# Weighed values of attention divided on VectorE by 32x32 squares, without turns on TensorE

**Profile.** How to read it: one execution, slowest core, us unless ns; L and a number is a source line. 1 busy time by engine, 2 the same in 40 slices (tenths; PEclk the granted TensorE clock), 3 DMA queues, 4 the chain that set the end, 5 groups by cost and what they waited for, 6 DMA issues and landing times.

```text
span 676.9 us, 16763 instructions
## 1 busy us (share of the span) xinstructions
PE 648.3 (96%) x5376; PEld 551.1 (81%) x5376; DVE 387.5 (57%) x1052; ACT 448.5 (66%) x956; POOL 247.4 (37%) x265
## 2 busy tenths in 40 slices
PE   8689999999999999999999999999999999999984
PEld 8578788888888788888888898888888788888763
DVE  4567666767667653535262626262625776777644
ACT  4357877778787865747474746565656777877652
POOL 4427526443354534141313422222313544563100
PEclk9979999999999999999999999999999999999998
DMA  4746655457686772424242626252524577564210
GB/s 135 198 134 199 194 146 164 134 157 192 182 236 183 193 178 79 129 85 125 76 136 71 167 73 151 86 154 69 157 77 138 136 192 194 166 159 143 73 50 32
DMA packets 94517, 93.82 MB, mean 139 GB/s; under 512 B 17440, under 2 KB 84384, under 8 KB 94448
## 3 DMA queue, kind: packets, MB, share of 16 engines
q1 hardware_dynamic: 90848, 87.21, 45.7%
q10 hardware_dynamic: 2736, 3.34, 1.8%
q0 software_dynamic: 864, 2.40, 1.2%
HBM read 28.69 MB, written 6.29 MB: 52 GB/s over the span
## 4 chain that ended last, share of the span: by engine, by line
PE 76%; issue 6%; DVE 5%; DMA 5%; ACT 4%; SPq 2%; ACTq 1%; POOL 0%; DVEq 0%; POOLq 0%
PE ps_s L548 13%; PE ps_o L613 12%; PE ps_t L594 10%; PE ps_d L679 8%; PE ps_d L668 8%; PE ps_a L494 6%; PE ps_d L642 4%; PE ps_o L494 4%; PE ps_t L589 3%; DMA stack<-stack 2%; PE ps_d L632 2%; PE ps_d L649 2%; DVE ps_s L858 1%; SPq L393 1%; ACT v_c L1127 1%
## 5 line engine op out<-in xcount | busy, mean ns | idle before, releaser
L1138 ACT ACTIVATE probs<-ps_t 128x512 f32<-128x512 f32 x384 | 227.4, 598 | 142.6 <-PE ps_t L594 139.0
L852 DVE TENSOR_REDUCE mx<-ps_s 128x2 f32<-128x512 f32 x288 | 194.9, 689 | 166.8 <-PE ps_s L548 164.5
L548 PE MATMUL ps_s<-stack 96*128 96x256 f32 x576 | 131.3, 311 | 6.7 <-DVE mx L858 3.0
L594 PE MATMUL ps_t<-stack 100*128 100x256 f32 x576 | 116.4, 284 | 1.3 <-ACT probs L1138 1.3
L858 DVE CUSTOM_DVE_ANT_0 ps_s<-ps_s,bias 128x256 f32<-128x256 f32 x192 | 78.1, 448 | 56.0 <-PE ps_s L548 55.1
L548 PEld LDWEIGHTS ps_s<-stack 96*128 96x128 f32 x576 | 91.8, 192 | 15.0 <-DVE mx L858 6.9
L613 PE MATMUL ps_o<-probs,v_c 128*32 128x256 f32 x1520 | 92.0, 382 | 0.5 <-ACT kf L1061 0.5
L594 PEld LDWEIGHTS ps_t<-stack 100*128 100x128 f32 x576 | 89.1, 190 | 3.3 <-ACT probs L1138 2.4
L1308 POOL TENSOR_TENSOR q_parts<-qf,q_parts 128x512 fp32r<-128x512 f32 x23 | 29.2, 1270 | 142.8 <-ACT q_parts L1087 142.8
L1341 POOL COPY bias_c<-bias_a 128x512 bf16<-128x512 bf16 x24 | 14.6, 609 | 159.8 <-issue 97.9
L613 PEld LDWEIGHTS ps_o<-probs,v_c 128*32 128x32 f32 x1520 | 44.6, 109 | 31.2 <-issue 0.7
(11 more groups left out here) (140 smaller groups left out, 1049.9 us busy)
## 6 DMA issues: line engine op xcount, KB each, us to landing
stack<-q_parts SPq DMA_DIRECT2D x144, 128.0 KB, 2.8
stack<-k_parts SPq DMA_DIRECT2D x144, 128.0 KB, 2.6
stack<-stack SPq DMA_DIRECT2D x96, 192.0 KB, 3.4
x_wait<-res SPq DMA_DIRECT2D x16, 256.0 KB, 2.3
xq<-x_wait SPq DMA_DIRECT2D x16, 256.0 KB, 3.2
xkv<-in_ctx SPq DMA_DIRECT2D x16, 256.0 KB, 3.9
res<-x_wait SPq DMA_DIRECT2D x16, 256.0 KB, 2.8
raw<-in_mask SPq DMA_DIRECT2D x16, 256.0 KB, 4.7
```

Of the source, the lines that this page charges most:

```text
L548: last = mm(ps_s[slot % 2][:, q * TOKENS:(q + 1) * TOKENS], q_stack[j][b.p][0:STACK_ROWS, slab, q * P:(q + 1) * P], k_stack[0:STACK_ROWS], ...
L594: last = mm(ps_t[slot % 2][:, k * TOKENS:(k + 1) * TOKENS], k_stack[0:MAX_ROWS, k * P:(k + 1) * P], q_stack[j][c.p][0:MAX_ROWS, slab, :], ...
L852: nc.vector.tensor_reduce(mx[b.p][:, :, place[0], place[1], place[2]], ps_s[slot % 2][:].rearrange("p (t q) -> p t q", t=HALVES), AXIS.X, ...
L1138: nc.scalar.activation(probs[:, probs_at(block_of(slot), slot % BLOCK_SLOTS)], ps_t[slot % 2][:], ACT.Exp, scale=SCALE).then_inc(exp_done, 1)
```

**Timings so far.**

- time, median of 3 runs: 679.63 us
- the profiled execution's own time: 678.76 us
- its span in the trace: 676.9 us, granted TensorE clock 0.989
- TensorE busy: 648.3 us, 96%
- VectorE busy: 387.5 us, 57%
- ScalarE busy: 448.5 us, 66%
- GpSimd busy: 247.4 us, 37%
- VectorE, ScalarE, TensorE busy in 200 to 250 us (stages 0 and 1 meet): 32.84, 39.43, 49.53 us
- the same in 300 to 350 us (stage 1): 24.54, 31.59, 49.86 us

**Computes.**

```python
scores = jnp.where(mask, jnp.einsum('bhqd,bhkd->bhqk', q, k) / sqrt(dk), -1e9)
prob = softmax(scores, axis=-1)
out = jnp.einsum('bhqk,bhkd->bhqd', prob, v)              # the weighed values
out = out.transpose(0, 2, 1, 3).reshape(b, lq, d)
x = x + (out @ Wo + bo)                                   # stages 0 and 1
x = x + (relu(x @ W1 + b1) @ W2 + b2)                     # after stage 1
x = layernorm(out @ Wo + x) * gamma + beta                # stage 2
```

**Patch.** Both blocks of weighed values are turned on VectorE by 32x32 squares straight from `ps_o` (block 0 in slot 12 of its own step, block 1 in slot 1 of the next); VectorE takes the reciprocals, multiplies, and turns the result back by 32x32 squares into SBUF (block 0 in slot 0, block 1 in slot 2). ScalarE adds the bias from there in slots 1 and 5. The eight and the four transposes of a unit on TensorE and the two copies of `ps_o` on ScalarE are gone; the last unit keeps its own path. The order of the features changes, and the rows of the output weights with it. The q projection goes from slot 4 to 2, that of k from 5 to 4, the copy of v from 1 to 0, the output projection of stage 0 from 7 to 6.

```diff
 AT = {
-    "pe_turn_sums": (3, 3), "dve_normalise": (3, 3), "pe_turn_ctx": (6, 5, 5), "act_take_ctx": (6, 5, 5),
-    "pe_project_out": ((7, 7), (6, 6), (6, 6)), "dve_residual": (8, 7), "dve_norm": 7, "pool_rstd": 9,
+    "dve_turn_weighed": (12, 1), "dve_divide": (0, 2), "act_take_ctx": (1, 5),
+    "pe_project_out": (6, 6), "dve_residual": 7, "dve_norm": 7, "pool_rstd": 9,
     "dve_centre": 11, "dve_norm_out": (14, 15), "pe_hidden": (9, 10, 10, 11), "act_relu": (9, 10, 10, 11),
     "pe_ffn_out": (12, 13, 14, 14), "dve_ffn_residual": (14, 15),
     "act_max_hi": (8, 0), "dve_max_lo": (9, 1), "pe_turn_max": (10, 3), "act_take_max": (10, 3),
-    "pe_weigh": (8, 0), "act_take_sums": (11, 1),
+    "pe_weigh": (8, 0), 
     "pool_bias": 1, "pool_hand_over": 14, "pool_bias_t": 14, "pe_count": 3, "dve_some": 3,
-    "pe_q": (4, 4), "dve_take_q": 4, "act_part_q": 5, "pool_lo_q": 6, "pe_k": (5, 5), "act_take_k": 6, "act_part_k": (7, 6, 6), "pool_lo_k": 8,
+    "pe_q": (2, 2), "dve_take_q": 4, "act_part_q": 5, "pool_lo_q": 6, "pe_k": (4, 4), "act_take_k": 6, "act_part_k": (7, 6, 6), "pool_lo_k": 8,
     "pe_fill_v": (4, 5), "act_load_ffn": 14, "act_last_sums": 9, "pe_last_residual": 9, "pe_last_sums": 12, "dve_last_normalise": 12, "pe_last_ctx": 13, "pe_last_weigh": 12,
-    "act_k_first": (13, 4), "act_turn_joint": (2, 8), "pe_v": ((12, 14), (12, 13), (12, 14)), "act_take_v": 1, "act_x_hi": 14, "pool_x_lo": 14,
+    "act_k_first": (13, 4), "act_turn_joint": (2, 8), "pe_v": ((12, 14), (12, 13), (12, 14)), "act_take_v": 0, "act_x_hi": 14, "pool_x_lo": 14,
 }
...
-            def turn_sums(d, q):
-
-                if q == 0:
-                    reached(pe, sums_out, d, 2, 2)
-                    reached(pe, d_done, d, 1, 1, back=1)
-                for g in range(GROUPS):
-                    last = nc.tensor.transpose(ps_d[q][:, g * P:(g + 1) * P], sums[:, g, q * P:(q + 1) * P], ident[:])
-                last.then_inc(sums_turned, 1)
-
-            def turn_ctx(d):
-                reached(pe, normed, d, 2, 2)
-                for f in range(HALVES):
-                    for q in range(HALVES):
-                        last = nc.tensor.transpose(ps_d[0][:, f * TOKENS + q * P:f * TOKENS + (q + 1) * P],
-                                                   ctx_tok[:, q, f * P:(f + 1) * P], ident[:])
-                last.then_inc(ctx_turned, 1)
-
             def project_out(d, m):
                 if m == 0:
                     reached(pe, ctx_out, d, HALVES, HALVES)
+                    reached(pe, d_done, d, 1, 1, back=1)
...
-            def normalise(d, q):
-                reached(dve, sums_turned, d, HALVES, q + 1)
-                reached(dve, normed, d, 2, 2, back=1)
-                nc.vector.reciprocal(rcp[:, q], ps_d[q][:].rearrange("p (s c) -> p s c", c=32)[:, :, HEAD]
-                                     ).then_inc(rcp_set, 1)
-                reached(dve, ctx_turned, d, 1, 1, back=1)
-                reached(dve, rcp_set, d, 2, q + 1)
-                of = ps_d[q][:].rearrange("p (s c) -> p s c", c=32)[:, :, 0:HEAD]
-                to = ctx_tok[:, q].rearrange("p (s r) -> p s r", r=HEAD)
-                nc.vector.tensor_tensor(to, of, rcp[:, q, :, None].broadcast_to([P, HEADS, HEAD]),
-                                        ALU.mult).then_inc(normed, 1)
+            def weighed_at(unit, j):
+
+                return sums[:, 0:2].rearrange("p s q -> p (s q)") if j == 0 and in_sbuf(unit) else ps_d[0][:]
+
+            def turn_weighed(c, j):
+
+
+                reached(dve, pv_mm, c, BLOCKS, j + 1)
+                if j == 0:
+                    reached(dve, normed, c, BLOCKS, BLOCKS, back=1)
+                else:
+                    reached(dve, normed, c, BLOCKS, 1)
+                    reached(dve, d_done, c, 1, 1, back=1)
+                nc.vector.transpose(weighed_at(c, j), ps_o[:]).then_inc(sums_out, 1)
+
+            def divide(d, j):
+
+
+                reached(dve, sums_out, d, BLOCKS, j + 1)
+                of = weighed_at(d, j).rearrange("p (g c f) -> p g c f", g=2, f=32)
+                by = rcp[:, j].rearrange("p (g c) -> p g c", g=2)
+                nc.vector.reciprocal(by, of[:, :, :, HEAD]).then_inc(rcp_set, 1)
+                reached(dve, d_done, d, 1, 1, back=1)
+                reached(dve, rcp_set, d, BLOCKS, j + 1)
+                divided = ps_d[1][:, j * TOKENS:(j + 1) * TOKENS]
+                nc.vector.tensor_tensor(divided.rearrange("p (c g f) -> p g c f", g=2, f=HEAD), of[:, :, :, 0:HEAD],
+                                        by[:, :, :, None].broadcast_to([P, 2, TOKENS // 32, HEAD]), ALU.mult).then_inc(normed, 1)
+                reached(dve, normed, d, BLOCKS, j + 1)
+                reached(dve, ctx_out, d, HALVES, j + 1, back=1)
+                nc.vector.transpose(sums[:, 2 + j], divided).then_inc(ctx_turned, 1)
...
-                    for q in range(HALVES):
-                        if d.valid and k == AT["dve_normalise"][q]:
-                            normalise(d, q)
+                    for j, of in ((0, c), (1, d)):
+                        if of.valid and not is_last(of) and k == AT["dve_turn_weighed"][j]:
+                            turn_weighed(of, j)
                     if a.valid and k == (0 if filling else AT["dve_take_q"]):
                         take_q(a)
                         if a.u_min == 0:
                             rest_of_first(e, a)
+                    if d.valid and d.stage < 2 and k == AT["dve_residual"]:
+                        residual(d)
                     if b.valid:
                         row_max(b, k)
-                    if d.valid and d.stage < 2 and k == AT["dve_residual"][d.stage]:
-                        residual(d)
+                    for j in range(BLOCKS):
+                        if d.valid and k == AT["dve_divide"][j]:
+                            divide(d, j)
...
-            def take_sums(c, half):
-                reached(act, pv_mm, c, BLOCKS, half + 1)
-                if half == 0:
-                    reached(act, sums_turned, c, HALVES, HALVES, back=1)
-                nc.scalar.copy(sums[:, 2 * half:2 * half + 2],
-                               ps_o[:].rearrange("p (g q) -> p g q", g=2)).then_inc(sums_out, 1)
-
-            def take_ctx(d):
-                reached(act, ctx_turned, d, 1, 1)
-                reached(act, o_mm, d, 1, 1, back=1)
-                for f in range(HALVES):
-                    nc.scalar.activation(ctx_feat[:, f], ps_d[0][:, f * TOKENS:(f + 1) * TOKENS], ACT.Identity,
-                                         bias=col(d.stage, "v")[:, f:f + 1]).then_inc(ctx_out, 1)
+            def take_sums(c):
+                reached(act, pv_mm, c, BLOCKS, 1)
+                nc.scalar.copy(sums[:, 0:2], ps_o[:].rearrange("p (g q) -> p g q", g=2)).then_inc(sums_out, 1)
+
+            def take_ctx(d, f):
+                if f == 0:
+                    reached(act, o_mm, d, 1, 1, back=1)
+                    reached(act, d_done, d, 1, 1, back=1)
+                reached(act, ctx_turned, d, HALVES, f + 1)
+                nc.scalar.activation(ctx_feat[:, f], sums[:, 2 + f], ACT.Identity,
+                                     bias=col(d.stage, "v")[:, f:f + 1]).then_inc(ctx_out, 1)
...
+    turned = np.concatenate([np.arange(HEAD) + HEAD * head_of(j * BLOCK_SLOTS + g * 4 + i)
+                             for j in range(BLOCKS) for i in range(4) for g in range(2)])
     stacked = np.arange(WIDTH).reshape(BLOCKS, 2, BLOCK_PAIRS, HEAD).transpose(0, 1, 3, 2).reshape(-1)
     order = {"q": stacked, "k": stacked, "v": by_slot, "o": np.arange(WIDTH)}
...
-            ins[f"w{c}{s}"] = w[by_slot] if c == "o" else w[:, order[c]]
+            ins[f"w{c}{s}"] = w[turned] if c == "o" else w[:, order[c]]
```

More of the change, by code:

```diff
@@ L92, in __init__, with in_sbuf @@
         self.batch = self.u - BATCH * self.stage
+def in_sbuf(unit):
+    return unit.stage == 1 or unit.u_min == 2 * BATCH
 def reached(eng, sem, unit, per, count, back=0):
@@ L134, in work @@
                 has_stage = ahead in STAGED and 0 <= u < UNITS
-                out.append((u // BATCH if has_stage else 0 <= u < UNITS, u >= 2))
+                out.append((u // BATCH if has_stage else 0 <= u < UNITS, u >= 2, ahead == -2 and u == 2 * BATCH))
         return out
@@ L308, in build @@
         m_turned, s_mm, t_mm, pv_mm = sem("m_turned"), sem("s_mm"), sem("t_mm"), sem("pv_mm")
-        sums_turned, ctx_turned, o_mm = sem("sums_turned"), sem("ctx_turned"), sem("o_mm")
+        ctx_turned, o_mm = sem("ctx_turned"), sem("o_mm")
         hid_mm, ffn_mm = sem("hid_mm"), sem("ffn_mm")
@@ L757, in step @@
                             project_v(a, m)
-                    if d.valid and k == AT["pe_turn_ctx"][d.stage]:
-                        turn_ctx(d)
                     if a.valid and not filling and k == AT["pe_count"]:
@@ L764, in step @@
                             turn_max(of, j, a)
-                    for q in range(HALVES):
```

(30 more changed lines are left out.)

**After the run.** The edit cost 5.9% of the run time.

The changed kernel takes 719.51 us (median of 4 runs, 718.62 to 720.38) against 679.52 us before: ratio 1.0588, 95% interval 1.0565 to 1.0612. It is 40.0 us slower.

The account below looks back on a forecast made before the run. The prediction took TensorE, busy 96% of the span, to bound the kernel: 679.6 us less 31 us of removed transposes plus 4 us of new waits gave about 653 us, range 644 to 666.

Parts of the forecast that it names:

- saves 31 us: TensorE, transposes removed: first weight load to next work, together 1.35 us a unit, 31 us over 23 units.
- with the q projection now in slot 2, TensorE has work of its own while VectorE divides: Stages 0 and 2: q fills TensorE during divisions, two score banks give slack of two slots; 4 us allowed for waits.
- In stage 1 it is half idle and hides the addition wholly: VectorE in stage 1: half idle, so its added 2.2 us a unit would cost no time there.
- The 4 us lost to new waits: TensorE in stages 0 and 2: allowance of 4 us for new waits, set against the 31 us saved.
- The strongest way to the other side: VectorE's 2.2 us before row maxima in 15 units, stages 0 and 2: TensorE waits 33 us, 682 us; slower given 0.04.
- 0.69 and 0.43 estimated: VectorE's added turns, 128x512 and 128x256, in us each; two of each a unit, 2.2 us, 51 us in all.

**Why the prediction was wrong.**

The prediction said that TensorE bounds the kernel, that taking twelve turns a unit off it saves 31 us, that only 4 us of that are lost to new waits, and so 653 us, in a range of 644 to 666. The kernel took 719.5 us, 40.0 us more than before and 66 us more than forecast. Of these 66 us some 35 came from the new slots of the projections; some 31 came from the rest of the change, which lost again what TensorE had saved.

**The main cause: the new slots of the projections.** With q in slot 2, k in slot 4 and the copy of v in slot 0, and nothing else changed in the old kernel, it took 708.8 us in place of 679.5, 29.3 us more. With those three put back and the rest of the change kept, it took 684.3 us: 35.2 of the 40.0 us went. The mean steps of stages 0, 1 and 2 show the same: 21.6, 34.8 and 22.5 us before, 23.1, 36.1 and 24.1 with the moves alone, 21.6, 34.7 and 23.3 with the rest of the change alone. k must not overwrite its bank until VectorE has set the mask row (`some`, computed from TensorE's count of masked keys in that bank), and VectorE can't set it until ScalarE has copied the maxima out of that bank. One slot earlier, and without q ahead of it, k meets that wait: 32.7 us over the span in the changed kernel, none before, 10.7 us with the moves alone. The two parts also make each other worse (29.3 + 4.9 = 34.2, together 40.0): with the turns off TensorE, their 0.87 us a unit no longer stand before k, some 19 us over 22 units by estimate, of the 22 us by which k's wait is longer. That VectorE divides the second block ahead of the mask row counts for less: with that division behind the mask row the kernel took 716.4 us, only 3 us less, and k still waited 28.6 us, now for ScalarE's copy.

k's own wait is not the whole price of the slots. With q back in slot 4, ahead of k, k waited 1.6 us in all, and the kernel still took 700.6 us: waits for row maxima (32.9 us) and before the count (13.6 us) had come in its place. Why they come back there was not tested.

**The step that failed** was "with the q projection now in slot 2, TensorE has work of its own while VectorE divides": the moves were taken as free filling, without a price. The wait of k for the mask row stood in the code, and the trace before showed how little room there was. These are the count, q, the mask row and k of one step (start us, us, engine):

```profile
213.65 0.11 PEld L487 LDWEIGHTS ps_o<-bias_a,ones 128*128 128x128 bf16 x2
...
215.34 1.49 PEld L494 LDWEIGHTS ps_a<-xq_parts,wq 128*128 128x128 f32 x12
...
215.79 0.42 DVE L831 TENSOR_SCALAR some<-ps_o 128x256 bf16<-128x256 f32 x1 [1.02 <-ACT m_rows L1121]
...
217.24 1.49 PEld L494 LDWEIGHTS ps_o<-xkv_parts,wk 128*128 128x128 f32 x12
```

The mask row begins 2.1 us after the count and ends at 216.21; k is loaded 1.0 us later, and between the count and k TensorE had eight turns, two slots of scores and q to do. To take the turns and q out from there and bring k forward had to make a wait. q in slot 2 paid as well: it waits for the copy of v, and with k put back into slot 5 but q left in slot 2 the kernel still took 699.9 us. How much of that is q's and how much the copy of v's wasn't separated. In one thing the step was right: with q in slot 2 the count doesn't wait for VectorE's turn of the second block, for which it waited 12.5 us when q, k and v were put back.

**"In stage 1 it is half idle and hides the addition wholly"** held only by half. With the three slots put back a step of stage 1 took 34.7 us against 34.8 before: VectorE's addition made it no longer, but the 1.26 us that TensorE's turns had taken there were lost again, most of them in waits of its weight loads (15.5 us over seven steps, before 8.0). In the changed kernel, with the new slots, the step grew by 1.7 us. The wait is not for VectorE's free time but for the end of a chain in its queue: row maximum, reciprocal, product, turn, mask row, then k. The chain that ended last, in a step of stage 1 of the changed kernel (start us, us, what), has no other engine between, though ScalarE's copy, as said, ends little earlier:

```profile
360.40 0.69 DVE mx L836
361.10 0.17 DVE rcp L872
...
361.37 0.45 DVE ps_d L876
...
361.84 0.08 DVE sums L880
...
362.21 0.40 DVE some L815
362.61 0.23 issue
362.83 1.68 PE ps_o L499 x12
```

**The 4 us lost to new waits** were mis-sized even without the moves. With the three slots put back TensorE's weight loads waited 28.5 us more than before, nearly all that the turns save, and the kernel took 684.3 us, 4.9 us longer than before. (The output projection of stage 0 kept its new slot there; its share is open.) The count waits 12.5 us for the turn of the second block out of the bank (before 0.2), scores 23.4 us for row maxima (before 15.7), the output projection 11.3 us for the features (before 1.7, and 4.7 for the turn that is gone). With the reciprocals and products left out as well it took 677.5 us, and the count's wait fell from 12.5 to 1.5 us, so the length of VectorE's queue is a part of it; most of the other waits stayed. What TensorE lost in work it got back in waits.

**The strongest way to the other side** in the prediction had VectorE's added time stand before the row maxima in stages 0 and 2, and ended at 682 us. In the changed kernel the waits for row maxima rose only from 15.7 to 25.3 us; that is not what made it slow. With the three slots put back the time, 684.3 us, came close to that 682, but not by that mechanism: row maxima cost 7.7 us more there, not 33.

**What was right**: the turns on VectorE cost 0.72 and 0.45 us against 0.69 and 0.43 estimated, and TensorE lost the turns, 29.9 us by the distances of all 23 units against the 31 read from one; ScalarE lost its copies (448.5 to 428.4 us busy).

**The clock** is a smaller part. The granted clock is 0.974 after and 0.989 before. A window of 20 us near the end, before and then after (stretch: its length, TensorE, weight loads, VectorE, ScalarE, GpSimd busy, granted clock, DMA share, GB/s):

```profile
660.00:680.00 20.00, 8.22 (x69) 5.13 (x67) 6.92 (x30) 4.84 (x10) 1.59 (x9) 0.84 0.08 27
```

```profile
660.00:680.00 20.00, 18.33 (x137) 13.57 (x135) 13.20 (x43) 11.19 (x25) 1.53 (x8) 0.83 0.26 80
```

These means hide two levels. In windows of 2 us the changed kernel has half speed, 1.2 GHz in place of 2.4, in 668 to 674 us and in 692 to 698 us, and full speed between; both times TensorE had just been partly idle (busy 1.26 of 2 us in 666 to 668, 0.21 of 2 us in 690 to 692). Apart from these it falls only at the very end, where TensorE has stopped: in the last 4 to 6 us of the span, before and after. Near the start, in 20 to 40 us, the granted clock is 0.64 after and 0.77 before. By the granted clocks, the work so lost is 717.8 x 0.026 - 676.9 x 0.011 = 11.2 us at most. The steps had grown by 1.6 to 2.1 us in stretches at full clock, so the clock does not explain the outcome. Nor does it at equal clocks: at 0.979 the changed kernel took 718.6 us in one run, the kernel before 680.3 and 680.8 us in two.

**What to carry to other kernels.**

When an engine is full because its queue was filled around other engines' chains, work taken out of it or moved in it lays those chains open: list for each moved or uncovered instruction what it waits for, and read from the trace when that was ready before, not how busy its producer is. A producer that is half idle can still be late, because it works through its queue in order. Where two chains end together at one instruction, shortening one shows nothing; try the slots and the new work apart before judging either.

**What the runs showed of the hardware that was not expected.**

A tiny operation of VectorE on 24 columns (`mx_parts`, line 848 after) takes 0.14 us at least, 0.18 in the median and 1.03 us at most. Of the 18 that take over 0.3 us, 15 end within 0.05 us of the end of an operation of GpSimd on two SBUF tiles (before the change all 14 do). From the timeline of the changed kernel:

```profile
224.51 1.27 POOL L1305 TENSOR_TENSOR xkv_parts<-xkv,xkv_parts 128x512 fp32r<-128x512 f32 x1
...
224.87 0.96 DVE L848 TENSOR_TENSOR mx_parts<-mx,mx_parts 128x24 fp32r<-128x24 f32 x1
...
225.75 0.72 DVE L864 STREAM_TRANSPOSE ps_d<-ps_o 128x512 f32<-128x512 f32 x1
```

GpSimd's ends at 225.78, VectorE's at 225.83, and the turn of the second block behind it starts only at 225.75. SBUF — State Buffer, a page of the Trainium skill, says in "Summary: rules for kernel authors" that a VectorE operation with two SBUF inputs and a GpSimd operation that reads SBUF exclude each other, the later one waiting for the whole of the other; this trace agrees, 0.96 against 0.14 us. The group's mean was 343 ns before and 422 ns after, with 14 and 18 long ones, so the new schedule ran into it more; as 48 operations of 0.08 us it is 3.8 us of VectorE's time.
